# Attention and FFN kernel on one core: a lag of its own for every operation, new engine orders and PSUM banks, maxima and hidden layer kept in PSUM, both norms ended on ScalarE

## What was changed

The six stages with a lag each are replaced by functions for single operations; each engine calls them in an order of its own, `g[n]` being the group that came in n steps ago by that engine's own count. The three shared PSUM banks are dealt out anew. The negated row maxima and their remainder lie in the first score bank instead of SBUF. Relu writes back into its PSUM bank, and the upper and the lower half of the hidden layer are taken from there; a bank is given on when the lower half is done. GpSimd adds epsilon, raises to -1/2 and computes -mean/deviation; ScalarE applies scale and shift for both norms, which VectorE did. Semaphores for maxima, scores and exponentials are kept per half, and the weights are loaded and split in the steps before their use. The arithmetic of the other operations and the matmuls are as before. Of the diff, most removed lines and the functions whose body only moved are cut.

```diff
-def stage_lags():
-    return {"N": 0, "A": 1, "B": 2, "C": 3, "G": 4, "F": 5}
-LAG = stage_lags()
...
-        minus_max, max_rest = sb("minus_max", [P, HEADS]), sb("max_rest", [P, HEADS])
+        minus_max, max_rest = scores[0][:, 0, 0:HEADS], scores[0][:, 0, HEADS:2 * HEADS]
...
-        FILLS = [("xnT", "A", "C", xnT_lo_done, 1), ("q", "A", "B", q_out, 1), ("x2T", "G", "A", x2T_lo_done, 1),
-                 ("k", "A", "C", k_out, 1), ("h0", "G", "B", hid_out, 4), ("h1", "G", "C", hid_out, 4),
-                 ("h2", "G", "A", hid_out, 4), ("h3", "G", "B", hid_out, 4), ("v", "A", "C", v_done, 1),
...
+        FILLS = [("h0", 4, "C", hid_lo_done, 4, 1), ("h1", 4, "B", hid_lo_done, 4, 2), ("h2", 4, "A", hid_lo_done, 4, 3),
+                 ("v", 1, "C", v_done, 1, 1), ("h3", 4, "B", hid_lo_done, 4, 4), ("xnT", 0, "C", xnT_lo_done, 1, 1),
+                 ("o", 3, "A", x2_done, 1, 1), ("q", 0, "C", q_out, 1, 1), ("f", 4, "A", y_done, 1, 1),
+                 ("x2T", 3, "C", x2T_lo_done, 1, 1), ("k", 0, "B", k_out, 1, 1)]
+        BANK_OF = {f[0]: bank[f[2]] for f in FILLS}
...
+            first = last_lag + 2 + (GROUPS - last_lag) % 2
...
+            def run_step(st):
+                g = [st.group(lag) for lag in range(8)]
+                pack(g[5])
+                rows_free(g[3])
+                query_rows(g[3], 0)
+                key_rows(g[3], 0)
+                store(g[7])
+                if st.k == 1 and not st.in_loop:
+                    load_weights("wk")
+                query_rows(g[3], 1)
+                if st.k == 1 and not st.in_loop:
+                    load_weights("wv")
+                query_rows(g[3], 2)
+                key_rows(g[3], 1)
+                key_rows(g[3], 2)
+                mask_rows(g[3])
+                load_mask(g[2])
+                load_residual(g[4])
+                load_x(g[0])
+                if st.k == 4 and not st.in_loop:
+                    load_weights("w2")
+                load_ctx(g[1])
+                if st.k == 0 and not st.in_loop:
+                    load_weights("wq")
+                if st.k == 2 and not st.in_loop:
+                    load_weights("wo")
+                if st.k == 3 and not st.in_loop:
+                    load_weights("w1")
+                if st.k == 1 and not st.in_loop:
+                    load_constants()
...
+            def deviation(g, mv, var, rstd, shift, ag, var_done, pow_done, shifted, used):
+                alone(pool, pool_passed, ag, g.count(GB, GB))
+                alone(pool, pool_passed, used, g.count(GB, 0))
+                nc.gpsimd.tensor_scalar(var[:, :], mv[:, :, 1], EPS, 1.0, ALU.add, ALU.mult).then_inc(var_done, 1)
+                alone(pool, pool_passed, var_done, g.count(1, 1))
+                nc.gpsimd.tensor_tensor(rstd[:, :], var[:, :], minus_half[:, :], ALU.pow).then_inc(pow_done, 1)
+                alone(pool, pool_passed, pow_done, g.count(1, 1))
+                for j in range(GB):
+                    nc.gpsimd.tensor_scalar(shift[:, j:j + 1], mv[:, j, 0:1], rstd[:, j:j + 1], -1.0, ALU.mult,
+                                            ALU.mult).then_inc(shifted, 1)
...
+                key_part(g[2], 0)
+                query_part(g[2], 2)
+                key_part(g[2], 1)
+                attn_normalised(g[4])
+                attn_top(g[4])
+                attn_bottom(g[4])
+                output_bias(g[5])
+                key_part(g[2], 2)
+                ffn_deviation(g[4])
+                context_top(g[1])
+                context_bottom(g[1])
+                if st.k == 3 and not st.in_loop:
+                    pool.wait_ge(ctx_lo_done, 3)
                     set_ones(1)
...
+                residual_bias(g[3])
+                query_deviation(g[0])
+                query_part(g[1], 0)
+                query_part(g[1], 1)
...
+            def normalise(g, src, rstd, shift, shifted, dst, used, done):
+                alone(act, act_passed, shifted, g.count(GB, GB))
+                alone(act, act_passed, used, g.count(1, 0))
+                for j in range(GB):
+                    nc.scalar.activation(dst[:, j, :], src[:, j, :], ACT.Identity, bias=shift[:, j:j + 1],
+                                         scale=rstd[:, j:j + 1]).then_inc(done, 1)
...
+            def hidden(g, i):
+                if g.live:
+                    alone(act, act_passed, hid_mm, g.count(4, i + 1))
+                    for u in range(2):
+                        f = 2 * i + u
+                        ins = nc.scalar.activation(BANK_OF[f"h{i}"][:, u, :], BANK_OF[f"h{i}"][:, u, :], ACT.Relu,
+                                                   bias=b1_col[:, f:f + 1])
+                    ins.then_inc(hid_out, 1)
+            def hidden_top(g, i):
+                if g.live:
+                    alone(act, act_passed, hid_out, g.count(4, i + 1))
+                    alone(act, act_passed, f_mm, g.count(1, 0))
+                    nc.scalar.activation(hid_hi[:, 2 * i:2 * i + 2, :], BANK_OF[f"h{i}"][:, :, :], ACT.Copy).then_inc(hid_hi_done, 1)
+            def run_step(st):
+                g = [st.group(lag) for lag in range(6)]
+                hidden_top(g[5], 2)
+                max_rows_out(g[3], 1)
+                if st.k == 1 and not st.in_loop:
+                    weights_hi("wv")
+                max_rows_move(g[3], 1)
+                hidden(g[5], 3)
+                query_norm_top(g[1])
+                if st.k == 4 and not st.in_loop:
+                    weights_hi("w2")
+                hidden_top(g[5], 3)
+                if st.k == 3 and not st.in_loop:
+                    weights_hi("w1")
+                exps(g[3], 1, 0)
+                exps(g[3], 1, 1)
+                queries_out(g[1])
+                attn_evac(g[3], 1)
+                ffn_norm(g[4])
+                max_rows_out(g[2], 0)
+                max_rows_move(g[2], 0)
+                queries_top(g[1])
+                if st.k == 0 and not st.in_loop:
+                    weights_hi("wq")
+                    weights_hi("wk")
+                ffn_norm_top(g[4])
+                query_norm(g[0])
+                keys_top(g[1])
+                exps(g[2], 0, 0)
+                if st.k == 1 and not st.in_loop:
+                    weights_hi("wo")
+                exps(g[2], 0, 1)
+                hidden(g[4], 0)
+                hidden_top(g[4], 0)
+                hidden(g[4], 1)
+                hidden_top(g[4], 1)
+                hidden(g[4], 2)
+                attn_evac(g[2], 0)
...
+            def maxima(g, j, half):
+                if g.live:
+                    alone(dve, dve_passed, plain_mm[half], g.count(GB, j + 1))
+                    if half == 1:
+                        alone(dve, dve_passed, max_done[0], g.count(GB, j + 1))
+                    nc.vector.tensor_reduce(minus_max[:, half * 8:half * 8 + 8], scores[half][:, :, :], axis=AX.X,
+                                            op=ALU.max, negate=True).then_inc(max_done[half], 1)
+            def maxima_split(g, j):
+                if g.live:
                     for half in range(2):
...
+                        alone(dve, dve_passed, max_done[half], g.count(GB, j + 1))
+                    alone(dve, dve_passed, maxT_mm, g.count(GB, j))
+                    nc.vector.tensor_copy(max_parts[:, 0, :], minus_max).then_inc(max_split, 1)
+                    dve.wait_ge(max_split, g.count(4 * GB, 4 * j + 1))
+                    nc.vector.tensor_tensor(max_rest, minus_max, max_parts[:, 0, :], ALU.subtract).then_inc(max_split, 1)
+                    dve.wait_ge(max_split, g.count(4 * GB, 4 * j + 2))
+                    nc.vector.tensor_copy(max_parts[:, 1, :], max_rest).then_inc(max_split, 1)
+                    dve.wait_ge(max_split, g.count(4 * GB, 4 * j + 3))
+                    nc.vector.tensor_tensor(max_parts[:, 2, :], max_rest, max_parts[:, 1, :], ALU.subtract).then_inc(max_split, 1)
...
+            def hidden_bottom(g, i):
+                if g.live:
+                    alone(dve, dve_passed, hid_hi_done, g.count(4, i + 1))
+                    nc.vector.tensor_tensor(hid_lo[:, 2 * i:2 * i + 2, :], BANK_OF[f"h{i}"][:, :, :],
                                             hid_hi[:, 2 * i:2 * i + 2, :].bitcast(fp32), ALU.subtract).then_inc(hid_lo_done, 1)
...
+                query_norm_bottom(g[2])
+                residual(g[5])
+                if st.k == 2 and not st.in_loop:
+                    weights_lo("wk")
+                ffn_statistics(g[5])
+                hidden_bottom(g[6], 3)
+                maxima(g[3], 0, 0)
+                maxima(g[3], 0, 1)
+                maxima_split(g[3], 0)
+                if st.k == 2 and not st.in_loop:
                     weights_lo("wv")
+                masks(g[2])
+                if st.k == 4 and not st.in_loop:
+                    weights_lo("w1")
+                if st.k == 5 and not st.in_loop:
+                    weights_lo("w2")
+                keys_out(g[2])
```

(155 more changed lines are left out.)

721 lines of the change are left out of this document (293 added, 428 removed).

## The program it belongs to

```python
# x, ctx: (64, 128, 256), 16 heads of 16, FFN 256 -> 1024 -> 256, fp32
q = layernorm(x) @ Wq + bq;  k = ctx @ Wk + bk;  v = ctx @ Wv + bv
energy = where(mask == 0, -1e20, einsum('nqhd,nkhd->nhqk', q, k))
attn = softmax(energy / sqrt(16))
x = x + (einsum('nhqk,nkhd->nqhd', attn, v) @ Wo + bo)
x = x + (relu(layernorm(x) @ W1 + b1) @ W2 + b2)
```

## Baseline

| | before |
|---|---|
| median of 3 runs | 896.32 us (895.53 to 897.21) |
| profiled execution | 900.64 us, span 898.8 us |
| TensorE busy | 817.1 us (91%), 9024 matmuls |
| VectorE busy | 781.8 us (87%) |
| ScalarE busy | 461.5 us (51%) |
| GpSimd busy | 503.6 us (56%) |

### Profiler output for the unedited kernel

One profiled execution on the slowest core, in us unless ns is written; L12 is line 12 of the kernel. 1 busy time (PEld: TensorE's weight loads), 2 busy tenths in 40 slices (PEclk: granted clock), 3 DMA queues, 4 the chain that ended last, 5 costly groups with the idle time before them and its releaser, 6 DMA issues.

```text
span 898.8 us, 27292 instructions
## 1 busy us (share of the span) xinstructions
PE 817.1 (91%) x9024; PEld 766.9 (85%) x9024; DVE 781.8 (87%) x1358; ACT 461.5 (51%) x839; POOL 503.6 (56%) x490
## 2 busy tenths in 40 slices
PE   4577999999999999999999999999999999999886
PEld 3467998889888888988888899888889988889886
DVE  6856999999999999999999999999999999998663
ACT  4233555565545556554555555456555544655442
POOL 5444576655556666555666655566565556655230
PEclk9677999999999999999999999999999999999999
DMA  7443444443334444334444433344443334434110
GB/s 244 132 132 97 139 137 127 138 145 110 116 123 135 125 136 145 111 117 120 135 125 136 147 113 115 118 135 125 136 148 114 115 117 134 125 107 121 48 49 24
DMA packets 106494, 110.41 MB, mean 123 GB/s; under 512 B 13664, under 2 KB 93408, under 8 KB 106208
## 3 DMA queue, kind: packets, MB, share of 16 engines
q1 hardware_dynamic: 103200, 109.23, 40.6%
q10 hardware_dynamic: 3264, 0.79, 0.4%
HBM read 32.91 MB, written 8.39 MB: 46 GB/s over the span
## 4 chain that ended last, share of the span: by engine, by line
PE 70%; DVE 14%; issue 6%; ACT 3%; DMA 1%; POOL 1%; DVEq 1%; ACTq 0%; POOLq 0%; SPq 0%
PE bank_A L693 23%; PE bank_B L693 16%; PE scores L707 12%; PE bank_C L693 10%; DVE hid_lo L570 6%; PE attn_ps L744 5%; DVE minus_max L550 4%; PE bank_C L754 2%; PE bank_A L754 1%; ACT hid L434 1%; DVE max_parts L555 1%; ACT hid_hi L441 1%; DMA q_rows<-max_rows 1%; PE attn_ps L725 1%; DMA denom<-attn_raw 1%
## 5 line engine op out<-in xcount | busy, mean ns | idle before, releaser
L419 ACT ACTIVATE probs<-scores 128x1024 f32<-128x1024 f32 x128 | 127.2, 1021 | 122.6 <-PE scores L707 122.6
L550 DVE TENSOR_REDUCE minus_max<-scores 128x8 f32<-128x1024 f32 x128 | 150.4, 1215 | 17.0 <-PE scores L707 16.2
L693 PE MATMUL bank_A<-w_hi,hid_lo 128*128 128x256 f32 x512 | 150.5, 294 | 8.8 <-DVE hid_lo L570 8.7
L570 DVE TENSOR_TENSOR hid_lo<-hid,hid_hi 128x512 fp32r<-128x512 f32 x128 | 143.4, 1155 | 9.2 <-ACT hid_hi L441 9.1
L693 PE MATMUL bank_A<-w_lo,hid_hi 128*128 128x256 f32 x512 | 143.0, 279 | 0.0
L693 PE MATMUL bank_A<-w_hi,hid_hi 128*128 128x256 f32 x512 | 142.9, 279 | 0.0
L337 POOL TENSOR_TENSOR q_rest<-q_rest,q_parts 128x512 f32<-128x512 f32 x32 | 37.4, 1170 | 185.1 <-ACT q_parts L460 185.1
L608 DVE RECIPROCAL denom<-denom 128x256 f32<-128x256 f32 x64 | 111.0, 1737 | 3.7 <-DMA denom<-attn_raw 3.7
L693 PEld LDWEIGHTS bank_A<-w_hi,hid_lo 128*128 128x128 f32 x512 | 96.1, 188 | 14.5 <-ACT hid L434 10.9
L693 PEld LDWEIGHTS bank_A<-w_lo,hid_hi 128*128 128x128 f32 x512 | 96.4, 188 | 0.0
L693 PEld LDWEIGHTS bank_A<-w_hi,hid_hi 128*128 128x128 f32 x512 | 96.0, 188 | 0.0
(11 more groups left out here) (115 smaller groups left out, 2550.5 us busy)
## 6 DMA issues: line engine op xcount, KB each, us to landing
q_rows<-q_parts SPq DMA_DIRECT2D x192, 128.0 KB, 2.4
k_rows<-k_parts SPq DMA_DIRECT2D x192, 128.0 KB
x_in<-in_x SPq DMA_DIRECT2D x32, 256.0 KB, 2.7
ctx_in<-in_ctx_t SPq DMA_DIRECT2D x32, 256.0 KB, 2.9
x_res<-in_x SPq DMA_DIRECT2D x32, 256.0 KB, 2.7
numer<-attn_raw SPq DMA_DIRECT2D x32, 256.0 KB, 2.4
denom<-attn_raw SPq DMA_DIRECT2D x32, 256.0 KB, 2.4
out<-x_bias SPq DMA_DIRECT2D x32, 256.0 KB, 2.2
```

The costliest lines, as they stand in the source:

```text
L419: nc.scalar.activation(probs[:, half * 8:half * 8 + 8, :], scores[half][:, :, :], ACT.Exp, scale=SCORE_SCALE).then_inc(probs_done, 1)
L550: nc.vector.tensor_reduce(minus_max[:, half * 8:half * 8 + 8], scores[half][:, :, :], axis=AX.X, op=ALU.max, negate=True).then_inc(max_don ...
L570: nc.vector.tensor_tensor(hid_lo[:, 2 * i:2 * i + 2, :], hid[i % 3][:, :, :], hid_hi[:, 2 * i:2 * i + 2, :].bitcast(fp32), ALU.subtract).t ...
L693: ins = nc.tensor.matmul(out_ap, lhs(a, k), rhs(b, k), start=first and n == 0, stop=last and n == len(runs) - 1)
```

## On the chip

Change in run time: -2.7%.

| | before | after |
|---|---|---|
| median | 895.92 us (895.33 to 897.21, 4 runs) | 872.08 us (871.64 to 872.90, 4 runs) |
| profiled execution, span | 900.64, 898.8 us | 872.90, 871.1 us |
| TensorE busy | 817.1 us | 818.5 us |
| VectorE busy | 781.8 us | 635.4 us |
| ScalarE busy | 461.5 us | 518.7 us |

The ratio is 0.9729 (95% interval 0.9711 to 0.9747): faster by 23.8 us, where 30 were forecast, inside the range. The profiled execution of before was 4.7 us above its median, that of after 0.8 us, so the two traces differ by more (27.7 us) than the medians do.

The account below looks back on a forecast made before the run. TensorE was taken to bound the steady part, idle 1.3 us per group waiting for VectorE. 32 groups x about 1.0 us saved, 2 us added for fill and drain: 896 - 32 + 2 = 866 us, range 851 to 884.

Parts of the forecast that it names:

- 1.3 us of idle TensorE per group: Steady part: TensorE idle 1.3 us of each 26.1 us group, waiting for VectorE's split maxima and lower half of hidden layer.
- 0.2 to 0.3 us had been left over: Steady part: 0.2 to 0.3 us of TensorE idle per group would remain, for banks held until the subtraction and more waits.
- The relief of VectorE: Work taken off VectorE, the engine TensorE waits for: 141 us in all, 4.4 us per group.
- the hidden subtraction: VectorE's subtraction for the hidden layer, one operand now in PSUM: from 1155 to about 690 ns, 60 us in all.
- The pieces named: VectorE loses both normalisations (32.0 and 26.0 us), additions of epsilon (22.7 us for the first norm's), and 60 us of hidden subtraction.
- the sum: 32 groups x about 1.0 us = 32 us gained, 2 us added for fill and drain: 896 - 32 + 2 = 866 us.
- its twin with a PSUM operand: x2T_lo on VectorE, equally shaped, about 690 ns; the hidden subtraction should fall to that from 1155.
- The rival with 905 us: Held banks and ScalarE's longer queue delay exponentials and products 1.5 us more per group; longer fill; about 905 us; slower: chance 0.09.
- 4 us of matmuls between the scores and the transpose: New TensorE order puts about 4 us of other matmuls between a plain score product and its maxima's transpose.
- the fill and drain: Start and end of the kernel: about 61 us before, 2 us more after the change.
- The later loads of weights: In the fill: later weight loads, with one more step, add 2 us.

## Review

### Why the prediction was right, and where it erred

**The main cause.** TensorE bounded the kernel and waited for VectorE; it stopped waiting. In the steady part the period of a group fell from 26.1 to 24.9 us, and TensorE's idle time from 28.7 to 0.7 us of 600. TensorE's own work did not change (817.1 and 818.5 us). With just the two norms ended on ScalarE and the maxima in PSUM, in the old order of the instructions, the kernel took 878.3 us beside 897.2 us for the kernel before: 19 us, and every wait of TensorE for VectorE was gone from the steady part. The new orders, lags and banks, changed as one, added 7.4 us (878.3 to 871.0 us, two kernels with the same work on each engine). The hidden layer in PSUM, the last piece, added nothing (871.0 without it, 872.1 with it).

**What bounds the kernel** was read rightly: 1.3 us of idle TensorE per group, of which the waits for the split maxima were the larger part. All but 0.03 us of it went, where 0.2 to 0.3 us had been left over; the steady gain was 1.18 us per group and not 1.0, 38 us and not 32.

**The relief of VectorE** was forecast as at least 141 us and measured as 146 us, and the hidden subtraction as 690 ns and measured as 687. The pieces named (norms, epsilon, hidden subtraction) gave 142 us; that the whole is so close is luck, since the split of the maxima lost another 37 us (82.1 to 45.2 us) that was not forecast, and `keep` and the maxima themselves grew by 23 and 7 us. And the sum took that relief as one quantity, and it isn't. The largest piece of it, the hidden subtraction in PSUM, was worth nothing in the new order: with the hidden layer back in SBUF alone VectorE had 29 us more to do and the kernel took 871.0 us. The end of the norms was worth 16 us: put back alone, at the one place tried, 888.1 us. And the maxima's place in PSUM, which had no term in the sum, is what the new order stands on: put back in SBUF alone, the kernel took 943.1 us, 71 us more. VectorE was busy for only 81% of that kernel's steady part (486.7 of 600 us), and TensorE still waited 1.1 us at each transpose. What counts is not how much work VectorE has, but whether it stands in a chain that TensorE waits for: between a score product and the transpose of its maxima here, and in front of the transpose of the normalised rows in the run with the norms put back. "TensorE waits because VectorE, nearly as full, comes late", as the forecast had it, names the right engine and half of the reason.

**Why those few elements cost so much** is shown by the durations: the four operations that split 128x16 maxima take 704 ns with their source in PSUM, 1283 ns in the old order in SBUF, and 2326 ns in the new order in SBUF. In the timeline of that last kernel, of 172 such operations from 200 to 800 us, 108 took over 0.2 us, and each of the 108 ended 0.02 to 0.04 us after a GpSimd instruction did; with the source in PSUM none of 193 took over 0.2 us. The Trainium skill, SBUF — State Buffer, Who interferes with whom, says that VectorE and GpSimd share one pair of SBUF ports under an exclusive lock, which a VectorE instruction needs when it has two SBUF inputs (against a GpSimd instruction that reads SBUF) or runs in a two-port mode, and that the loser waits for the whole instruction; with at most one SBUF input outside those modes there is no contention. The trace agrees: the first subtraction of the split took 1064 ns with both inputs in SBUF and 182 with one in PSUM, the first cast 557 and 174. The last subtraction, also with both inputs in SBUF, took 175 ns on average; in the timeline read one by one no GpSimd instruction ran beside it. In which mode the casts ran no trace shows. The forecast had read the 1155 ns of the hidden subtraction against the 690 ns of its twin with a PSUM operand, and so had the difference, but not its reason, and missed that the operations on the critical chain had it too.

**The other way round.** The rival with 905 us blamed banks held for longer and ScalarE's queue. TensorE waited for neither in the steady part. Nor does 905 us follow from its words: 1.5 us more per group over 32 groups are 48 us, which with the 2 us of fill would give 946 us; 904 us is what 1.5 us of waits per group in place of 1.3 would give. The real danger of the new order lay elsewhere: with VectorE's old work it takes 947.7 us, 50 us slower than before. That the order puts 4 us of matmuls between the scores and the transpose was true (in the kernel after, the plain scores end at 507.96 us and the transpose starts at 512.03 us) and was no protection.

**The term that was mis-sized** is the fill and drain: 2 us more were forecast. By the medians and the traces' periods it rose from 61 us to 75 us (872.1 - 32 x 24.92). The profiled run of before was 4.7 us slower than its median. If it lost them in its fill, these 14 us and the 38 us of steady gain stand; if in its steady part, they are about 9 and 33 us. The count of matmuls in the first 120 us comes from the same trace and does not settle it: 833 before and 757 after, 76 fewer, 6.7 us; but two other kernels in the old order (norms on ScalarE and maxima in PSUM, and the maxima in PSUM alone) issued 878 and 918, at a granted clock of 0.83 between 30 and 60 us where the trace of before has 0.63. That speaks for a slow fill in that trace and for the larger rise; whether the clock was cause or consequence is not shown.

One order is shown to be a part of the rise: GpSimd set the ones of the second row buffer only after the third group's context, and the second group's rows could not be placed before. Done where GpSimd was idle, the kernel took 866.1 us, 6 us less, and issued 825 matmuls in the first 120 us. The later loads of weights, on which the 2 us rested, show no wait of TensorE. So 866 us, the number forecast, was reached only with this memset moved; in the kernel as changed, by the medians, a steady gain 6 us larger than forecast and a fill and drain 12 us dearer than forecast left 872 us. The two errors pull in opposite directions, and it is luck that so much of them cancelled.

**Left open:** the remaining difference of the fills, what the full 60 us of the old hidden subtraction would cost in the new order, what the norms would cost at a better place in VectorE's queue, and whether moving them alone would help in the old order.

### What to carry to other kernels

Small operations on VectorE that stand in a chain should read PSUM, or at least not meet GpSimd: look for the same operation on the same shape whose means differ (174 and 597 ns here), and see in the timeline whether their ends coincide with GpSimd's. Saved busy time of an engine that feeds the bound is worth something only in front of the wait that ends last; a piece taken off behind it (29 us here) was worth nothing, and a piece that shortens one wait in a queue that is full can come back as the next wait (902.6 us beside 897.4). Judge a new order of instructions together with the durations it will meet, and a longer software pipeline by what its fill steps wait for.

### What the runs showed of the hardware

A VectorE operation on 16 elements per partition lasted up to 1.32 us when it met a GpSimd instruction (0.17 us undisturbed), and the effect is mutual: the split of the attention's upper half on GpSimd, 128x512, took 1082 ns on average in the old order with the maxima in PSUM, where VectorE's hidden subtractions start with it, 638 ns in the kernel before, and 618 ns in the kernel after, in which VectorE doesn't collide with it. The comparison for `keep`, SBUF to SBUF, went from 302 to 1038 ns in the kernel after, and took 303 ns in the same order with the maxima in SBUF, where it comes later and misses GpSimd; it cost nothing, since TensorE did not wait for it.
